# Starting every product on its high halves, and waiting for the low halves behind them

### What does this kernel compute?

```python
# layers 0 and 1 (adj_tri: strict upper triangle of adj; diag_mask: its diagonal)
m_left, m_right = h @ W_left[l].T, h @ W_right[l].T
u_left, u_right = (h @ m_left^T) / sqrt(384), (h @ m_right^T) / sqrt(384)
u = u_left * adj_tri + u_left * diag_mask + u_right * adj_tri^T
e = exp(u) * adj
attention = e / (e.sum(2) + 1e-10)
ctx = attention @ (h @ W_lin[l].T + b_lin[l])
h = relu(_layer_norm(ctx, ln_a[l], ln_b[l]))     # (z - mean) / (std + 1e-3) * a + b
# after layer 1: x = _layernorm(x + h); h = x
# layers 2 and 3
a = softmax(h @ h^T / sqrt(384))
attn = a * adj / ((a * adj).sum(-1) + 1e-10)
ctx = (attn * upper) @ (h @ wl.T + bl) + diag(attn) * (h @ ws.T + bs) + (attn * lower) @ (h @ wr.T + br)
h = relu((ctx - mean) / sqrt(var + 1e-12) * g + beta)
# after layer 3: out = _layernorm(x + h)
```

### What does the change do?

A projection, which makes the two sides of one block of columns into the halves of one bank, now goes over its three feature blocks with high x high and low weight x high features for both sides, waits for the low features, and then does the six matmuls on these. A value product puts its three matmuls on low features last, and waits for the low features ahead of these. A context does the high x high matmuls of both row blocks, then waits for the low halves of the values, then does the rest, with the wait for the low probabilities ahead of the last pass of row block 0. The waits for high features are made for each feature block. In the merge, DVE adds each row block's sum by itself. Number and shapes of the matmuls stay.

```diff
             def featured_hi(i, item, k):
                 _, l, s, _ = item
-                if not plain(l - 1):
+                if l == 0:
+                    pe.wait_ge(xT_hi[s], i + 1)
+                elif not plain(l - 1):
                     pe.wait_ge(chunk_hi_done, KC * CHUNK_AT[i, (TURN, l - 1, s, 0)] + k + 1)
                 elif k == 0:
                     pe.wait_ge(turn_hi, TURN_HI_AT[i, (TURN, l - 1, s, 0)] + 1)

             def project(i, item):
                 _, l, s, g = item
+                out = bank(i, item)
+                sides = [(out[:, half * S:(half + 1) * S], 3 * l + 1 - half) for half in range(2)]
+                for k in range(KC):
+                    featured_hi(i, item, k)
+                    for half, (to, w) in enumerate(sides):
+                        for part, st in enumerate(weight(w, k, tile(g))):
+                            nc.tensor.matmul(to, st, hT[s][:, 0, k, :], start=(k + half + part == 0), stop=False,
+                                             skip_group_check=True)
                 featured(i, item)
-                out = bank(i, item)
-                for half in range(2):
-                    side = 1 - half
-                    last = product(out[:, half * S:(half + 1) * S],
-                                   [weight(3 * l + side, k, tile(g)) + features(s, k, slice(0, S)) for k in range(KC)],
-                                   fresh=(half == 0))
+                for k in range(KC):
+                    for to, w in sides:
+                        last = nc.tensor.matmul(to, w_hi[:, w, k, tile(g)], hT[s][:, 1, k, :], start=False,
+                                                stop=(k == KC - 1), skip_group_check=True)
                 last.then_inc(gemm_filled, 1)

             def values(i, item, w):
                 _, l, s, r = item
-                featured(i, item)
                 pe.wait_ge(seeded, SEED_AT[i, item] + 1)
                 out = gemm_ps[GEMM_AT[i, item] % GEMM_BANKS]
                 product(out[:, 0:D], [features(s, k, tile(r)) + weight(w, k, slice(0, D)) for k in range(KC)],
+                        (2,), lambda: featured(i, item), lambda k: featured_hi(i, item, k),
                         fresh=False).then_inc(gemm_filled, 1)
...
             def context(i, item):
+                kinds = (VALUE,) if l < 2 else (LEFT, RIGHT)
+                def terms(r):
+                    if l < 2:
+                        return [(2 * j + r, val[s], j) for j in range(ROWS)]
+                    return [(3 * r, val_r, r), (3 * r + 1, val[s], r), (3 * r + 2, val[s] if r == 0 else val_r, 1 - r)]
+                def passes(r, p, v):
+                    for m, (block, buf, j) in enumerate(terms(r)):
+                        last = nc.tensor.matmul(ctx_ps[:, r, 0:VW], probsT[s][:, p, tile(block)], buf[:, v, j, :],
+                                                start=(p + v + m == 0), stop=(p == 1 and m == len(terms(r)) - 1),
+                                                skip_group_check=True)
+                    return last
                 if l < 2:
                     pe.wait_ge(attn_hi_done[s], i * 2 + l + 1)
-                    for r in range(ROWS):
-                        released(pe, i, (VALUE, l, s, r))
                 else:
                     pe.wait_ge(turn_hi, TURN_HI_AT[i, (TURN_PROBS, l, s, 0)] + 1)
-                    for r in range(ROWS):
-                        released(pe, i, (LEFT, l, s, r))
-                        released(pe, i, (RIGHT, l, s, r))
...
+                for r in range(ROWS):
+                    for kind in kinds:
+                        pe.wait_ge(hi_done, HI_AT[i, (kind, l, s, r)] + 1)
+                for r in range(ROWS):
                     if n in (1, 2):
                         pe.wait_ge(z_ready[n - 1][r], i * 3 + 1)
                     else:
                         pe.wait_ge(ctx_free[r], i * 6 + max(n - 2, 0))
...
-                    product(ctx_ps[:, r, 0:VW], terms, *(((2,), split) if r == 0 else ())).then_inc(ctx_filled, 1)
+                    passes(r, 0, 0)
+                for r in range(ROWS):
+                    for kind in kinds:
+                        released(pe, i, (kind, l, s, r))
+                for r in range(ROWS):
+                    passes(r, 0, 1)
+                    if r == 0:
+                        if l < 2:
+                            pe.wait_ge(probsT_ready, i * 4 + n + 1)
+                        else:
+                            pe.wait_ge(turn_free, TURN_AT[i, (TURN_PROBS, l, s, 0)] + 1)
+                    passes(r, 1, 0).then_inc(ctx_filled, 1)
...
             def merge(i, item):
                     dve.wait_ge(ctx_filled, i * 16 + 2 * nth(item) + 1 + r)
-                    if r == ROWS - 1:
-                        step(vec.tensor_tensor(col(s, QSUM), row_sums, col(s, QSUM), ALU.add))
+                    step(vec.tensor_tensor(col(s, QSUM + r, 1), ctx_ps[:, r, D:D + 1], col(s, QSUM + r, 1), ALU.add))
```

### Where does the old version spend its time?

How to read it: one execution, slowest core, us unless ns; L and a number is a source line. 1 busy time by engine, 2 the same in 40 slices (tenths; PEclk the granted TensorE clock), 3 DMA queues, 4 the chain that set the end, 5 groups by cost and what they waited for, 6 DMA issues and landing times.

```text
span 2083.5 us, 36228 instructions
## 1 busy us (share of the span) xinstructions
PE 2041.2 (98%) x13252; PEld 1999.2 (96%) x13252; DVE 1506.8 (72%) x4173; ACT 1059.9 (51%) x2309; POOL 207.3 (10%) x427
## 2 busy tenths in 40 slices
PE   7999999999999999999999999999999999999996
PEld 7999999999999999999999999999999999999996
DVE  6867677676777767777677776767767677676776
ACT  5564544546454454544545545455464544546454
POOL 0101001010010100101010110110101001010010
PEclk9999999999999999999999999999999999999999
DMA  6110010100101010010100101001010010101100
GB/s 205 54 50 20 24 46 16 54 16 31 39 16 54 16 46 24 17 54 24 39 24 16 54 24 47 16 22 56 16 52 18 24 47 16 54 16 31 39 1 16
DMA packets 62255, 74.70 MB, mean 36 GB/s; under 512 B 3840, under 2 KB 61824, under 8 KB 61952
## 3 DMA queue, kind: packets, MB, share of 16 engines
q1 hardware_dynamic: 62080, 72.37, 10.7%
HBM read 59.77 MB, written 12.58 MB: 35 GB/s over the span
## 4 chain that ended last, share of the span: by engine, by line
PE 90%; DVE 7%; issue 2%; ACT 1%; DMA 1%; DVEq 0%; POOL 0%; SPq 0%; ACTq 0%; POOLq 0%
PE gemm_ps L381 67%; PE ctx_ps L381 17%; PE turn_ps L488 4%; PE turn_ps L473 2%; DVE arena L868 1%; DVE small L806 1%; DVE arena L843 1%; DVE arena L857 1%; DVE scores L762 1%; DVE arena L791 1%; DVE val L711 0%; DMA x_mid<-w_dram 0%; ACT val L587 0%; DVE probsT L765 0%; DVE probsT L788 0%
## 5 line engine op out<-in xcount | busy, mean ns | idle before, releaser
L381 PE MATMUL gemm_ps<-w_hi,hT 128*128 128x384 f32 x3072 | 847.1, 341 | 4.8 <-ACT gemm_ps L582 4.8
L381 PEld LDWEIGHTS gemm_ps<-w_hi,hT 128*128 128x128 f32 x3072 | 562.9, 188 | 8.3 <-issue 8.3
L381 PE MATMUL gemm_ps<-w_lo,hT 128*128 128x384 f32 x1536 | 519.0, 338 | 0.0
L381 PE MATMUL gemm_ps<-hT,w_hi 128*128 128x256 f32 x2304 | 420.0, 283 | 7.2 <-DVE hT L720 7.2
L381 PEld LDWEIGHTS gemm_ps<-hT,w_hi 128*128 128x128 f32 x2304 | 362.5, 189 | 8.0 <-issue 7.9
L381 PE MATMUL gemm_ps<-hT,w_lo 128*128 128x256 f32 x1152 | 325.8, 283 | 0.0
L1001 POOL TENSOR_TENSOR small<-small,exps 128x2 f32<-128x2 f32 x192 | 142.6, 743 | 1705.8 <-DVE small L925 866.9
L582 ACT COPY gemm_ps<-bias_rows 128x384 f32<-128x384 f32 x512 | 243.6, 488 | 119.4 <-DVE val L711 73.6
L381 PEld LDWEIGHTS gemm_ps<-w_lo,hT 128*128 128x128 f32 x1536 | 288.8, 188 | 0.0
L381 PE MATMUL ctx_ps<-val,probsT 128*128 128x386 f32 x1344 | 282.6, 341 | 4.9 <-DVE probsT L765 4.7
L381 PEld LDWEIGHTS ctx_ps<-val,probsT 128*128 128x128 f32 x1344 | 234.3, 189 | 11.9 <-DVE probsT L765 8.3
(11 more groups left out here) (91 smaller groups left out, 2369.4 us busy)
## 6 DMA issues: line engine op xcount, KB each, us to landing
x_in<-x_dram SPq DMA_DIRECT2D x32, 384.0 KB, 3.2
out_dram<-arena SPq DMA_DIRECT2D x32, 384.0 KB, 2.4
arena<-xT_dram SPq DMA_DIRECT2D x30, 384.0 KB, 3.2
adj<-adj_dram SPq DMA_DIRECT2D x32, 256.0 KB, 2.7
adjT<-adjT_dram SPq DMA_DIRECT2D x32, 256.0 KB, 3.0
sym<-adjT_dram SPq DMA_DIRECT2D x32, 256.0 KB, 3.7
x_mid<-w_dram SPq DMA_DIRECT2D x28, 192.0 KB, 2.4
arena<-w_dram SPq DMA_DIRECT2D x8, 192.0 KB, 5.0
```

What stands on the lines that cost most here:

```text
L381: ins = nc.tensor.matmul(out, st, mv, start=(fresh and done == 0), stop=(done == len(first + last) - 1), skip_group_check=not fresh)
```

### How long did it take before?

| | before |
|---|---|
| median of 3 runs | 2085.77 us (2084.09 to 2086.56) |
| the profiled execution | 2085.27 us, span 2083.5 us |
| PE (matmuls) busy | 2041.2 us, 98% |
| PEld (weight loads) busy | 1999.2 us, 96% |
| DVE busy | 1506.8 us, 72% |
| ACT busy | 1059.9 us, 51% |
| POOL busy | 207.3 us, 10% |
| chain that ended last | PE 90%, DVE 7%, issue 2%, ACT 1%, DMA 1% |

### What did the forecast say?

The prediction took TensorE to bound the kernel where the change acts: 2085.8 - 6.2 (context stops) - 2.4 (value product's hT waits) + 1.0 (waits on DVE) = 2078.2 us, between 2070 and 2085.5.

### Did it help?

Run time stayed within half a per cent, down by 0.32%.

| | before | after |
|---|---|---|
| median | 2085.91 us (2084.09 to 2087.08, 8 runs) | 2079.11 us (2078.36 to 2080.16, 8 runs) |
| the profiled execution | 2085.27 us, span 2083.5 us | 2079.01 us, span 2077.3 us |
| PE busy | 2041.2 us | 2037.6 us |
| PEld busy | 1999.2 us | 2002.4 us |
| DVE busy | 1506.8 us | 1513.4 us |

The ratio of the times is 0.9968, with a 95% interval of 0.9957 to 0.9979: 6.8 us less.

The account below looks back on a forecast made before the run.

Parts of the forecast that it names:

- one stop of 0.4 us in each pair: Ahead of layer 2's context: 0.39 us idle for val_r's low half, covered by six high matmuls (1.06 us); about 6.2 us.
- Projections and values: Value product behind the turn of layer 1: its waits for hT's low half, 2.4 us in 15 stops, would be covered.
- 17 stops ahead of contexts: Weight loads ahead of contexts: 8.1 us over the run, one stop of 1.8 us; the 16 steady ones about 6.2 us.
- The cost on DVE: One more column addition in each of 64 merges, about 0.16 us; 1 us counted for waits on DVE that come back.
- late release of row block 1's bank: Rival at ctx_ps: freed late, 0.1 us stops in 128 contexts plus longer merges give about 2091 us; chance of slower 0.06.

Follow-up runs that it names:

- contexts alone: Against the changed kernel, projections and values put back in the old order, contexts and the merge's sums kept new: 2077.94 us, ratio 0.996.
- the late first pair: Against the changed kernel, the first pair's projections and values wait for the low features ahead of their first matmul again: 2077.46 us, ratio 0.996.

### Why was the prediction right in its time and wrong in parts?

**The main cause, as predicted: one stop of 0.4 us in each pair.** A context is the product of attention probabilities and values. The prediction said that the layer 2 context of the first stream stands still for the low half of its values (val_r), which DVE makes, and that its matmuls on high halves would cover that. They do: before, DVE finished the low half at 1120.80 us and the context loaded its first weights at 1121.03; after, the context loads them 0.21 us before DVE is through. The weight loads' stop is put down to issue, which names no releaser, but the matmuls' own idle time ahead of such contexts, before, names DVE's low half for most of it:

```profile
L381 PE MATMUL ctx_ps<-val_r,probsT 128*128 128x386 f32 x576 | 143.9, 340 | 4.5 <-DVE val_r L711 3.0 <-issue 1.5
```

With only this context put in the new order, 16 of 128, the kernel took 2079.59 us against 2085.89 before, 6.3 us less, where the whole change brought 6.8 us and all contexts without the rest of it 7.95 us. The prediction had 16 x 0.39 = 6.2 us for it; the pair period fell by 0.41 us in that kernel, 6.6 us over 16 pairs. The seven other contexts of a pair, which the prediction gave nothing, brought 0.07 us a pair more.

**Projections and values: wrong.** The prediction gave them 2.4 us, from 15 stops of products on the low half of the features (hT) behind the turn of layer 1, and took these for value products. They aren't. In the timeline before, such a stop stands in the score product:

```profile
1105.07 1.84 PEld L381 LDWEIGHTS gemm_ps<-hT 128*128 128x128 f32 x15 [0.16 <-DVE hT L723]
```

gemm_ps<-hT, with no weights w in it, is the score of layer 2, whose first row block had its high halves first and its wait for the low ones behind three matmuls already before the change; the stop stands ahead of the other 15 of its 18. With projections and values alone in the new order, 13 of these stops were listed still (2.0 us), the period stayed at 127.82 us, and the kernel took 2087.81 us, 1.9 us more than before. The line of the waits names only the bank that is written, and all products share line 381; the page's own groups, which name the operands, had all 2.4 us under this product:

```profile
L381 PEld LDWEIGHTS gemm_ps<-hT 128*128 128x128 f32 x1152 | 144.7, 191 | 2.5 <-DVE hT L723 2.4
```

A stop ahead of a value product (gemm_ps<-w_hi,hT) there was too, put down to issue, and this half of the change removed it, for nothing. Before:

```profile
1112.40 0.19 PEld L381 LDWEIGHTS gemm_ps<-w_hi,hT 128*128 128x128 f32 x1 [0.17 <-issue]
...
1116.12 0.64 PEld L473 LDWEIGHTS turn_ps<-ident,arena 128*128 128x128 f32 x6 [0.62 <-DVE arena L793]
```

With projections and values alone, the stop of 0.17 us is gone and the turn behind it still waits for DVE, a little longer:

```profile
1118.47 0.64 PEld L482 LDWEIGHTS turn_ps<-ident,arena 128*128 128x128 f32 x6 [0.67 <-DVE arena L802]
```

From the turn of layer 1 to this turn it is 13.92 us before (1102.20 to 1116.12) and 13.93 us then (1104.54 to 1118.47). A stop counts only if nothing behind it waits for another engine anyway.

**The beginning: not in the sum at all.** The full change loses 2.25 us up to the first turn of layer 1, and with projections and values alone it is 2.29 us. The first matmul starts at 9.08 us instead of 11.07. Half of that is the change, which no longer waits for the 0.96 us in which DVE makes the low half of the first features; the other half is scatter of the loads, since ScalarE's high copy of these features started at 8.11 us instead of 9.11 in this trace, and at 7.98 to 8.05 us in the traces of contexts alone, of one context a pair and of the late first pair, which all wait for the low half as before. The early start wins nothing, for the value products near 27 us wait for ScalarE, which is held by the weight loads. The chain after the change:

```profile
17.36 8.30 DMA x_mid<-w_dram
25.68 0.51 ACT w_hi L580
...
26.62 0.48 ACT gemm_ps L595
27.15 6.40 PE gemm_ps L381 x27
```

So TensorE's weight loads stand still for 5.85 us instead of 3.63 ahead of these products. Ahead of the attention context near 53 us they stand for 1.94 us instead of 1.16, because DVE, which makes its probabilities, itself stood still for a block of weights that had landed late. Before and after:

```profile
48.62 1.02 DVE L702 TENSOR_TENSOR w_lo<-x_mid,w_hi 128x384 fp32r<-128x384 f32 x2
```

```profile
50.24 0.56 DVE L715 TENSOR_TENSOR w_lo<-x_mid,w_hi 128x384 fp32r<-128x384 f32 x1 [0.68 <-ACT w_hi L580]
```

The load of that block took 3.62 us, where the median of these loads is 2.4 us, and 3.89 us with projections and values alone, where DVE stood still for 0.95 us; the four kernels whose first pair starts late (the one before, contexts alone, one context a pair, the late first pair) have no such stop of DVE. How the early start makes this load late isn't shown. Behind the second stop TensorE's clock fell to 1.2 GHz, which it hadn't before. With the first pair started as before and the rest of the change kept, that context's twelve matmuls took 2.39 us instead of 3.67, and the kernel took 2077.46 us, 1.65 us less. That the early start costs is shown by that run, and by the 1.9 us that projections and values alone cost; that the lower clock is the most of it is read from the traces, one of each kernel.

**The end: left out, 0.85 us.** The prediction counted 17 stops ahead of contexts and took the longest, of 1.8 us, out as not steady. It stands ahead of the last context of the kernel, where it is on the path to the end. Before, and after, where a shorter one and one for the low probabilities are left:

```profile
2067.34 0.30 PEld L381 LDWEIGHTS ctx_ps<-val_r,probsT 128*128 128x128 f32 x2 [1.77 <-issue]
```

```profile
2061.84 0.19 PEld L515 LDWEIGHTS ctx_ps<-val_r,probsT 128*128 128x128 f32 x1 [0.77 <-issue]
...
2062.69 0.19 PEld L515 LDWEIGHTS ctx_ps<-val_r,probsT 128*128 128x128 f32 x1 [0.38 <-DVE probsT L965]
```

From the last turn of layer 1 to the end of the span it was 86.80 us before, 86.39 us with the one context of a pair changed, and 85.54 us with all: (86.39 - 85.54) = 0.85 us more for the rest.

**The cost on DVE: none seen.** The prediction put 1 us for waits on DVE that come back. DVE's busy time rose by 6.6 us, 0.10 us for each of the 64 additional sums, where the prediction had 0.16 us; but the kernel that had the new contexts and these sums had a period of 127.33 us, shorter than the 127.41 us of the kernel that had only one new context and the old sums. A cost smaller than what the other contexts gain would not show in this. The feared late release of row block 1's bank, the half of ctx_ps that now must be free earlier, shows nowhere: among the waits of the weight loads after the change none is for a reader of ctx_ps.

The forecast of 2078.2 us was 0.9 us from the 2079.11 us, but by terms that cancel, which is luck: 2.4 us too much for the projections and values and 1 us too much for DVE's cost; and, left out, gains of about 1 us from the other contexts and 0.85 us at the end, and a loss of about 2 us at the beginning.

### What carries over to other kernels?

Starting a product before all of its operands are there is worth only the stops that stand ahead of it: here one context in eight had one in each pair, and it gave 6.3 us of the 7.95 us that all contexts give. Before putting such an order everywhere, find for each stop the operands of the instruction that stood still, since a group of waits names only the tile that is written, and then look at what the engine waits for next: a stop of 0.17 us ahead of a value product went away without gain, as the turn behind it waits for DVE. An engine that starts early while what it needs next comes by a fixed time waits longer. Here the early start of the first pair cost 1.65 us, which a condition on the first pair gave back, and in both traces that have it TensorE's clock fell behind the longer stop.
